# Rank projection with ranks on partitions, x1 made transposed, and a new order of the first groups and transfers

## The diff under test

x1 is no longer made with rows on partitions. The mixing product takes `x` as the stationary tile and gives x1 transposed; its diagonal tile holds the identity as well, so the addition of x is part of the product, and VectorE picks the mixing weights by register instead of GpSimd copying them. The rank projection comes out with ranks on partitions; its rounded part and its rest lie in the two halves of one stationary tile, and B is split in hi and lo tiles. The residual is transposed into the sum of the down product by TensorE, and ScalarE copies the result out. The first four slots alternate between groups 0 and 1, both chunks of B of a group come in one transfer per sample and half, of 16 partitions, and the first down product stands ahead of the third slot.

```diff
+    slots = [(0, 0), (1, 0), (0, 1), (1, 1)] + [(g, c) for g in range(2, G) for c in range(NC)]
...
-            sp.dma_start(idx_i[:], idx.partition_broadcast(P)).then_inc(idx_in, 16)
+            sp.dma_start(idx_i[:], idx.partition_broadcast(1)).then_inc(idx_in, 16)
             load_x(sp, 0)
-            load_w(sp, 0)
+            load_w(sp, 0, Wg, 0, slice(0, 1))
+            load_w(sp, 1, Wg, 0, slice(1, 2))
+            load_x(sp, 1)
             sp.wait_ge(idx_in, 16)
...
                 for s in range(SG):
-                    rows = b_part(B_all[bass.ds(ns[s], 1), :, 0:2 * I].rearrange("a r i -> (a r) i"), c)
-                    sp.dma_start(b_part(b_raw[s * C:(s + 1) * C, g % 2], c), rows).then_inc(b_raw_in[g % 2][c], 16)
+                    for l in range(2):
+                        rows = B_all[bass.ds(ns[s], 1), l * R:(l + 1) * R, 0:2 * I].rearrange("a r i -> (a r) i")
+                        at = l * LR + s * R
+                        sp.dma_start(b_raw[at:at + R, g % 2].rearrange("p m i -> p (m i)"), rows
+                                     ).then_inc(b_raw_in[g % 2], 16)
...
-            ns = samples(0)
-            gather_b(0, 0, ns)
-            load_x(sp, 1)
-            load_w(sp, 1)
-            gather_b(0, 1, ns)
+            ns0 = samples(0)
+            gather_b(0, ns0)
+            load_w(sp, 3, Wg, 1, slice(0, 2))
+            ns1 = samples(1)
+            gather_b(1, ns1)
             sp.dma_start(ad_raw[:], A_down).then_inc(ad_in, 16)
             load_wd(0)
...
             act.dma_start(a_raw[:], A_in).then_inc(a_in, 16)
+            load_w(act, 2, Wu, 0, slice(0, 2))
+            load_w(act, 4, Wu, 1, slice(0, 2))
...
-                pe.matmul(l0_at(g), w0_diag[:, g].rearrange("p s c -> p (s c)"), x_sb[:, g],
-                          start=True, stop=True).then_inc(l0_done, 1)
+                    mm = pe.matmul(x1T_ps[:, k * P:(k + 1) * P], x_by_k[:, k], w0_diag[:, g], start=True, stop=True)
...
-                    mm = pe.matmul(a_at(g), xT[:, g, k],
-                                   a_grp[:, g % 2, k].rearrange("p m s r -> p (m s r)"),
+                    mm = pe.matmul(xaT_ps, a_grp[:, g % 2, k].rearrange("p m s r -> p (m s r)"), xT[:, g, k],
                                    start=(k == 0), stop=(k == K - 1))
...
+                for m, ps in enumerate((gate_ps[j % 2], up_ps[j % 2])):
+                    pe.matmul(ps[:], xa_parts[:, b, m], b_hi[:, b, m, cols], start=start, stop=False)
+                    mm = pe.matmul(ps[:], xa_parts[:, b, m], b_lo[:, b, m, cols], start=False, stop=stop)
...
+                    pe.matmul(by_k[:, k], xT[:, g, k], ident[:], is_transpose=True, start=(k == 0), stop=False,
+                              skip_group_check=True)
...
+            l0(0)
+            warm(WARM_MORE)
+            main_hi(0, 0, gate_ps[0][:], True)
+            rank_in(0, 0)
+            main_rest(0, 0, gate_ps[0][:], False)
+            l0(1)
+            up_main(0, True, False)
+            rank_in(1, 0)
+            rank_up(0, False, True)
+
+            gate_main(1, True, False)
             hidden_turn(0)
+            up_main(1, True, False)
+            rank_up(1, False, True)
+            down(0)
+
+            for j in range(2, J):
+                g, c = slots[j]
+                rank_up(j, True, False)
+                gate_main(j, False, True).then_inc(gate_done, 1)
+                hidden_turn(j - 1)
```

More of the change, by code:

```diff
@@ L37, in cond_resid_kernel, with end_of @@
     KK = NC * T
-    Q = G * NC
     LR = SG * R
     WX = 2 * LR + D
-    WARM = 9
-    assert 2 * LR == P and SG * C == P and 2 * R == C and BW == 2 * I + D
+    WARM, WARM_MORE = 9, 3
+    assert 2 * LR == P and SG * C == P and 2 * R == C and BW == 2 * I + D and NC == 2 and G >= 4
+    slots = [(0, 0), (1, 0), (0, 1), (1, 1)] + [(g, c) for g in range(2, G) for c in range(NC)]
+    J = len(slots)
+    slot_of = {gc: j for j, gc in enumerate(slots)}
+    def end_of(g):
+        return slot_of[g, NC - 1]
     with ExitStack() as ctx:
@@ L77, in cond_resid_kernel @@
         sign_lo = sb("sign_lo", [P, 1])
-        b_raw = sb("b_raw", [P, 2, 2 * I])
+        act_warm = sb("act_warm", [P, 1])
+        ident = sb("ident", [P, P])
+        pe_warm = sb("pe_warm", [P, P])
+        w0_rep = sb("w0_rep", [P, N, C])
+        w0_diag = sb("w0_diag", [P, G, P])
+        x_sb = sb("x_sb", [P, G, D])
+        xT = sb("xT", [P, G, K, P])
+        xs_hi = sb("xs_hi", [P, 2, K, P], F32R)
+        xs_lo = sb("xs_lo", [P, 2, K, P], F32R)
+        a_raw = sb("a_raw", [P, 2, N, K, R])
+        a_grp = sb("a_grp", [P, 2, K, 2, SG, R])
+        xa = sb("xa", [P, 2, P])
+        xa_parts = sb("xa_parts", [P, 2, 2, P], F32R)
+        w_raw = sb("w_raw", [P, NC, 2, K, CH])
+        w_hi = sb("w_hi", [P, 2, K, I], F32R)
+        w_lo = sb("w_lo", [P, 2, K, I], F32R)
+        b_raw = sb("b_raw", [P, 2, 2, I])
+        b_hi = sb("b_hi", [P, 2, 2, I], F32R)
+        b_lo = sb("b_lo", [P, 2, 2, I], F32R)
         bd_raw = sb("bd_raw", [P, 2, D])
-        b_grp = sb("b_grp", [P, 2, 2 * I], F32R)
         bd_grp = sb("bd_grp", [P, 2, D], F32R)
@@ L174, in cond_resid_kernel, with w_part, hidden_parts, hT_at @@
         out_ready = sem("out_ready")
-        def w_chunk(mat, c, arrived):
+        WD = slice(LR, LR + D)
+        def w_part(i, mat, c, ks):
             cols = slice(c * CH, (c + 1) * CH)
[L179 to L184, removed]
+            return w_raw[:, c, mat, ks], w_hi[:, mat, ks, cols], w_lo[:, mat, ks, cols], w_in[i]
         splits = [
[L186 to L191, removed]
-        ]
[L193 to L202, removed]
+            w_part(0, 0, 0, slice(0, 1)),
+            w_part(1, 0, 0, slice(1, 2)),
+            w_part(2, 1, 0, slice(0, 2)),
+            w_part(3, 0, 1, slice(0, 2)),
+            (wd_raw[:, 0], wdx[:, 0, 0:T, WD], wdx[:, 1, 0:T, WD], wd_in[0]),
+            w_part(4, 1, 1, slice(0, 2)),
+            (wd_raw[:, 1], wdx[:, 0, T:KK, WD], wdx[:, 1, T:KK, WD], wd_in[1]),
+        ]
+        W_SPLIT = {(0, 0, 0): 1, (0, 0, 1): 2, (1, 0, 0): 3, (1, 0, 1): 3,
+                   (0, 1, 0): 4, (0, 1, 1): 4, (1, 1, 0): 6, (1, 1, 1): 6}
+        WD_SPLIT = (5, 7)
+        def hidden_parts(j):
+            return [slice(0, T // 2), slice(T // 2, T)] if j == J - 1 else [slice(0, T)]
+        def hT_at(j, ts):
+            ps = up_ps[J % 2] if j == J - 1 and ts.start > 0 else hT_ps
             return ps.rearrange("p (t n) -> p t n", t=T)[:, ts]
@@ L338, in _ @@
             for g in range(2):
-                gather_w0(g, first_ns[g])
+                gather_a(g, first_ns[g])
             for g in range(2):
[L341 to L350, removed]
+                gather_ad(g, first_ns[g])
+            for g in range(2, G):
+                ns = adapters(g)
+                gather_a(g, ns)
+                gather_ad(g, ns)
         @block.scalar
@@ L370, in weight_hi, with rank_in_hi @@
+            def rank_in_hi(g):
+                act.wait_ge(xa_ready, g + 1)
+                if g >= 2:
+                    act.wait_ge(up_done, end_of(g - 2) + 1)
+                for m in range(2):
+                    hi = slice(m * LR, (m + 1) * LR)
+                    last = act.activation(xa_parts[hi, g % 2, m], xa[hi, g % 2], ACT.Copy)
+                last.then_inc(xa_hi_ready, 1)
             def weight_hi(i):
-                raw, hi, _, (arrived, count) = splits[i]
-                act.wait_ge(arrived, count)
+                raw, hi, _, arrived = splits[i]
+                act.wait_ge(arrived, 16)
@@ L422, in rank_hi, with hidden_hi @@
+            def hidden_hi(j):
+                if j >= 2:
+                    act.wait_ge(down_done, j - 1)
+                for i, ts in enumerate(hidden_parts(j)):
+                    act.wait_ge(hT_done, j + 1 + i)
+                    act.activation(hT_hi[:, j % 2, ts], hT_at(j, ts), ACT.Copy).then_inc(hT_hi_ready, 1)
             def rank_hi(g):
                 act.wait_ge(xdT_done, g + 1)
-                if g + 3 < G:
-                    act.wait_ge(xaT_done, g + 4)
                 if g >= 1:
@@ new lines, in _ @@
+            hidden_hi(1)
+            silu(2)
+            ad_hi(1)
+            weight_hi(6)
+            b_up_hi(1, 1)
+            bd_hi(0)
+            bd_hi(1)
+            for j in range(3, J):
+                g, c = slots[j]
+                hidden_hi(j - 1)
+                for r in range(G - 1):
+                    if end_of(r) + 2 == j:
+                        rank_hi(r)
+                silu(j)
+                if j == 3:
+                    x1_hi(2)
+                    x1T_out(2)
+                    b_up_hi(2, 0)
+                    rank_in_hi(2)
+                    b_up_hi(2, 1)
+                    ad_hi(2)
+                if j >= 4 and c == 0 and g + 1 < G:
+                    x1_hi(g + 1)
+                    x1T_out(g + 1)
+                    b_up_hi(g + 1, 0)
+                if j >= 4 and c == 1 and g + 1 < G:
```

(210 more changed lines are left out.)

576 lines of the change are left out of this document (172 added, 404 removed).

## What the kernel has to compute

```python
w = weights[subjects]
x = x + jnp.einsum('bct,bcd->bdt', x, w)          # x1: 32 x 32 mixing per sample

def lora(x, W, A, B, idx):
    return x @ W + (x @ A[idx]) @ B[idx]           # rank 16
gate = lora(x, Wg, Ag, Bg, idx)                    # 256 -> 1024
up   = lora(x, Wu, Au, Bu, idx)
h = silu(gate) * up
x = x + lora(h, Wd, Ad, Bd, idx)                   # 1024 -> 256
```

## Where the time went without the edit

| what | value |
|---|---|
| time, median of 3 runs | 131.78 us (127.44 to 132.61) |
| the profiled execution: span | 126.8 us |
| TensorE matmul busy | 118.7 us, 94% |
| TensorE weight load busy | 101.7 us, 80% |
| VectorE busy | 82.9 us, 65% |
| ScalarE busy | 60.7 us, 48% |
| GpSimd busy | 27.4 us, 22% |
| HBM read, written | 14.57 MB, 1.05 MB |

### One profiled run, no edit

One profiled execution on the slowest core, in us unless ns is written; L12 is line 12 of the kernel. 1 busy time (PEld: TensorE's weight loads), 2 busy tenths in 40 slices (PEclk: granted clock), 3 DMA queues, 4 the chain that ended last, 5 costly groups with the idle time before them and its releaser, 6 DMA issues.

```text
span 126.8 us, 2299 instructions
## 1 busy us (share of the span) xinstructions
PE 118.7 (94%) x646; PEld 101.7 (80%) x646; DVE 82.9 (65%) x138; ACT 60.7 (48%) x106; POOL 27.4 (22%) x103
## 2 busy tenths in 40 slices
PE   6579999959999999999999999999999999999991
PEld 6538886739989897888889898989898988897790
DVE  2057679699788878685839493877375848542631
ACT  4045857565984472918091816463463455303200
POOL 2282001999391008300420300030000000000000
PEclk9975699999999999999999999999999999999999
DMA  1999999999715736666150615053001000100101
GB/s 31 291 323 271 316 271 291 248 248 232 172 32 150 213 104 194 157 184 182 50 168 5 185 63 164 1 159 94 0 0 41 0 0 3 39 5 0 41 0 41
DMA packets 10859, 15.75 MB, mean 124 GB/s; under 512 B 2016, under 2 KB 5216, under 8 KB 10848
## 3 DMA queue, kind: packets, MB, share of 16 engines
q1 hardware_dynamic: 10560, 15.23, 44.3%
q10 hardware_dynamic: 288, 0.39, 0.9%
HBM read 14.57 MB, written 1.05 MB: 123 GB/s over the span
## 4 chain that ended last, share of the span: by engine, by line
PE 69%; DMA 11%; SPq 7%; DVE 5%; issue 4%; ACT 1%
DMA b_raw<-in_B_all 8%; PE y_ps L607 6%; PE y_ps L604 6%; PE y_ps L605 6%; PE hT_ps L585 5%; PE up_ps L535 5%; PE up_ps L531 5%; PE up_ps L543 4%; PE gate_ps L531 4%; PE gate_ps L535 4%; PE gate_ps L543 4%; SPq L246 4%; DMA idx_i<-in_idx 3%; PE gate_ps L551 2%; PE gate_ps L552 2%
## 5 line engine op out<-in xcount | busy, mean ns | idle before, releaser
L413 ACT ACTIVATE sg<-gate_ps 128x512 f32<-128x512 f32 x16 | 9.5, 594 | 41.0 <-PE gate_ps L552 41.0
L801 DVE TENSOR_TENSOR h<-up_ps,sg 128x512 f32<-128x512 f32 x16 | 17.3, 1080 | 9.3 <-issue 7.0
L765 DVE SCALAR_TENSOR_TENSOR b_grp<-b_raw,is_lo,b_grp 128x1024 fp32r<-128x1024 f32 x16 | 20.5, 1279 | 1.6 <-ACT b_grp L393 1.5
L793 DVE TENSOR_TENSOR hT_lo<-hT_ps,hT_hi 128x512 fp32r<-128x512 f32 (+1 forms) x16 | 10.7, 671 | 14.8 <-ACT hT_hi L420 14.8
L393 ACT ACTIVATE b_grp<-b_raw,sign_lo 128x1024 fp32r<-128x1024 f32 x16 | 18.5, 1157 | 2.9 <-DMA b_raw<-in_B_all 2.9
L604 PE MATMUL y_ps<-wdx,hT_hi 128*128 128x320 f32 x60 | 19.3, 322 | 0.0
L607 PE MATMUL y_ps<-wdx,hT_lo 128*128 128x320 f32 x60 | 18.6, 310 | 0.0
L332 POOL COPY ad_grp<-ad_raw 128x128 f32 x32 | 12.5, 431 | 28.2 <-DVE wdx L770 18.2
L605 PE MATMUL y_ps<-wdx,hT_hi 128*128 128x320 f32 x60 | 18.5, 309 | 0.0
L321 POOL COPY a_grp<-a_raw 128x64 f32 x32 | 9.6, 344 | 24.1 <-PE side_ps L513 22.1
L531 PE MATMUL up_ps<-w_hi,xs_hi 128*128 128x512 f32 x32 | 11.9, 455 | 0.0
(11 more groups left out here) (104 smaller groups left out, 212.1 us busy)
## 6 DMA issues: line engine op xcount, KB each, us to landing
b_raw<-in_B_all SPq DMA_DIRECT2D x64, 128.0 KB, 2.8
x_sb<-in_x SPq DMA_DIRECT2D x4, 256.0 KB, 9.0
w_raw<-in_Wg SPq DMA_DIRECT2D x2, 512.0 KB, 7.0
w_raw<-in_Wu SPq DMA_DIRECT2D x2, 512.0 KB, 8.9
wd_raw<-in_Wd SPq DMA_DIRECT2D x2, 512.0 KB, 12.4
bd_raw<-in_B_all SPq DMA_DIRECT2D x32, 32.0 KB, 1.9
out_dram<-out_sb SPq DMA_DIRECT2D x8, 128.0 KB, 1.8
ad_raw<-in_A_down SPq DMA_DIRECT2D x1, 512.0 KB, 10.5
```

The costliest lines, as they stand in the source:

```text
L765: dve.scalar_tensor_tensor(out=rows, in0=b_part(b_raw[:, g % 2], c), scalar=is_lo[:], in1=rows.bitcast(F32), op0=ALU.mult, op1=ALU.add).th ...
L793: dve.tensor_tensor(hT_lo[:, q % 2, ts], hT_at(q, ts), hT_hi[:, q % 2, ts].bitcast(F32), ALU.subtract).then_inc(hT_lo_ready, 1)
L801: dve.tensor_tensor(h[:, q % 2], up_ps[q % 2][:].rearrange("n (p t) -> n t p", t=T), sg[:, q % 2].rearrange("n (p t) -> n t p", t=T), ALU. ...
```

## Timing with the edit

The kernel now needs 13.4% more time.

The changed kernel takes 147.66 us (median of 4 runs, 144.91 to 149.9) where the kernel before takes 129.69 us over all its runs of that comparison. The ratio is 1.134, with a 95% interval from 1.119 to 1.149: the change makes the kernel slower by 13%. Some runs of most kernels were disturbed (longer at the same work); the ratios and the medians in the table of the experiments leave them out, one kernel there got no interval for that reason, and the profile of the kernel with transfers in chunks is of such a run, so that only its waits are read.

The account below looks back on a forecast made before the run. The prediction took TensorE to bound the kernel. Its terms, 1.5 + 2.5 + 1.55 - 1.5, sum to about 4 us saved, giving 127.7 us, from 122.0 to 132.0.

Parts of the forecast that it names:

- The step that failed: Steady state, 40 to 110 us: TensorE busy 69.94 of 70 us, so only TensorE work that disappears shortens the span.
- The net saving of 0.22 us a group: Each group: four transposes removed, two added for the residual; net 0.22 us, about 1.5 us over seven groups.
- The earlier first main product: Start: gathered copies, the add and transposes leave the chain ahead of the first main product, 2.5 us earlier than 10.42 us.
- The wait of 1.55 us at 28.17 us: Start: this TensorE wait of the kernel before was to disappear, saving 1.55 us.
- A new wait at the first down product: Down product ahead of third slot, adapter rows of two groups ahead of its weights: 1.5 us more than the old wait.
- The slow clock: Slower case: first down product waits for weights until after 30 us, TensorE's clock back at half; about 135 us.

## Looking back

### Why the prediction was wrong

The forecast was 127.7 us, from 131.78 us; the kernel took 147.66 us. The main cause of the outcome is the order of work in the engines' queues, not the transfers and not the new products. With the products and the transfers of the change kept, and only the order altered (rank products behind the main products; first down product behind the third slot; the operands at the start split in another order, with the down rank weights of the second group ahead of the third slot's hidden product), the time fell from 145.3 to 135.3 us, by 10.0 of the about 17 us that the change had lost (145.3 less 145.3 / 1.134).

- The step that failed: TensorE is full in the steady state, so only work taken from it counts. That was right for the kernel before (69.94 of 70 us busy from 40 to 110 us) and was taken over to the kernel after, where TensorE was busy for 66.20 us of the same stretch. A full engine in the old order says nothing about the new one. The old order kept other main products between an operand's making and its use; the new one does not. So the sum of the forecast had no term for the waits that the new order made: 2.57 us at the second down product, 2.50 us at the rank products of the fifth slot, and 0.25 us at the rank output of each of six groups. With only the order altered the first and the last went and the second fell to 1.29 us; TensorE's idle time fell from 19.0 to 13.4 us and its busy time from 124.0 to 119.6 us. Nor had the sum a term for the 3.14 us at the first rank product, whose rows of B landed at 17.03 us: that wait is one for a transfer, and stayed at 3.38 us in the altered order.
- The net saving of 0.22 us a group (fewer transposes) was right in mechanism and nearly in size: 13.47 us a group before and 13.30 us with order and first transfers altered. In the change itself a group took 13.76 us, because TensorE stood 0.25 us for the operand of the rank output and started slowly after it, 0.49 us in all. With the rank products alone put back behind the main ones, a group took 13.29 us.
- The earlier first main product was right: forecast 2.5 us earlier than 10.42 us, measured 2.15 us (8.27 us). It was worth nothing, since the second main product waited 1.64 us and started at 10.38 us, the first rank product then waited 3.14 us, and TensorE finished the first two slots at about 28 us instead of 23.5 us.
- The wait of 1.55 us at 28.17 us did go, as forecast, but its place was taken by others.
- A new wait at the first down product was forecast, 1.5 us more than the old one, because whole adapter rows go ahead of the down weights. The wait came and was short, 1.24 us at 29.09 us, after weights that landed at 25.80 us. The term leaves out the work that stood behind the wait: the kernel before had the third slot's gate and up main products (2.8 us) done when its first down product started at 28.49 us. What this is worth by itself no run shows clearly: with the first down product moved behind the third slot and the operands at the start put in another order, and nothing else changed, the kernel took 143.3 us, 2.0 us less, which is not clear of noise.
- The slow clock was named, as the way to 135 us, on the condition that the first down product waits until after 30 us. It started at 29.09 us, and the kernel was far slower than 135 us all the same. The clock did fall after other waits: the mean granted clock is 0.72 from 20 to 26 us, after the 3.14 us wait, and 0.72 from 50 to 56 us, around the 2.50 us wait, so half speed in part of each. Of the four rank products behind the 2.50 us wait the last two came at steps of 0.43 us, where 0.23 us is the step at full clock.

Late transfers were the strongest rival. With the adapter rows of the first two groups in chunks and nothing else changed the time fell by 5.4 us and the first rank product waited 0.89 instead of 3.14 us, so they seem a real part of the loss at the start. On top of the altered order they were worth 1.7 us, which is not clear of noise. The gains do not add: putting the rank products back behind the main ones gained 2.9 us alone and 7.6 us (141.2 to 133.6) when the other two edits stood, since a wait that is taken away is partly given to the next one in the queue.

What stays open is the last 5%: with order and first transfers altered together the ratio is 1.054 (1.036 to 1.072). Up to 28 us that trace has waits of 1.79 and 0.96 us at rank products, and at the first group after the start two more, of 1.37 us at 45.00 us (for the rest of the rank projection) and of 1.34 us at 47.48 us (for the down rank projection of the first group). The kernel before prepared x1 and its rank projection two groups ahead and the change one; that this is part of the rest was only argued, no run restored it.

### What to carry to other kernels

A TensorE that is busy all the time is evidence for the order in which its work stands, as much as for the amount. When a change moves work nearer to what it needs, go through TensorE's queue and ask, of each instruction, which engine makes its last operand, what stands ahead of that in that engine's queue, and how much other TensorE work covers the time. Waits in one queue hide one another: judge an edit together with the others, or by leaving it out of the full set, since alone it may show little of its worth: putting the rank products back gained 2.9 us alone, within the noise, and 7.6 us beside the other edits.

### What the runs showed of the hardware

A short wait cost TensorE more than its length: after 0.25 us, in the kernel after, the next matmul of 256 columns took 0.36 us where its neighbour took 0.12 us in the chain of waits. The transfers of the change were no faster: from 8 to 20 us the DMA engines, busy all the time in both kernels, moved 248 GB/s where they had moved 287 GB/s, though two of the weights were issued from ScalarE's queue and each row of B came in one run of 8 KB. The Trainium skill, "DMA: Bandwidth & Descriptors", section "Issuing engines are not separate DMA queues", says that transfers issued by several engines run on the same 16 DMA engines and interleave; the two rates agree with that, and do not tell which of the changes made them lower.
